# Silu signalled earlier, down weights waited for by pieces, and a shared subtraction in an eight-core two-layer kernel

## The edit

Four things move. The transfers of `w2` come in the order 4, 0, 1, 2, 3 of its pieces, and each high part of the down projection waits for the piece that it needs, where before all five were waited for ahead of the first. The semaphore `up_mm`, on which silu waits, is raised by a batch's first up projection (batch 0: by both), no longer by its routing weights; VectorE gets waits of its own, for the second up projection before its first product and for the routing weights before its second, both on `down2_mm`. Of batch 5's low part GpSimd makes the first two chunks and VectorE the last two, between batch 6's cast and batch 6's own subtraction. TensorE takes batch 5's low part in two pairs, with batch 6's high part between them.

```diff
-            for n in range(5):
-                load_next(w2[:, 5 * n:5 * n + 5, :], d["w2"][:, 5 * n:5 * n + 5, :], "ld_moe", 12 + n)
+            for n, piece in enumerate((4, 0, 1, 2, 3)):
+                rows = slice(5 * piece, 5 * piece + 5)
+                load_next(w2[:, rows, :], d["w2"][:, rows, :], "ld_moe", 12 + n)
...
             def up_first(n):
                 if n >= 2:
                     pe.wait_ge(s["moe_sil"], n - 1)
-                return up(n, w1, 0)
+                up(n, w1, 0).then_inc(s["up_mm"], 1)
 
             def up_second(n):
                 if n >= 2:
                     pe.wait_ge(s["prod_ready"], n - 1)
-                return up(n, w3, 2)
+                up(n, w3, 2).then_inc(s["down2_mm"], 1)
...
-                last.then_inc(s["up_mm"], 1)
+                last.then_inc(s["down2_mm"], 1)
...
-            def down(n, part):
+            def down(n, part, first=0, size=4):
                 r, batch = n % 2, BATCHES[n]
-                for q, ic in enumerate(batch):
+                for q, ic in list(enumerate(batch))[first:first + size]:
...
             def down_high(n):
+                pe.wait_ge(s["ld_moe"], 16 * (13 + min(max(BATCHES[n]) // 5, 3) if n else 12))
                 pe.wait_ge(s["ghi_ready"], n + 1)
                 down(n, 0)
 
             def down_low(n):
                 if n == last_batch:
-                    pe.wait_ge(s["glo_last"], 1)
+                    pe.wait_ge(s["glo_last"], 2)
...
-            pe.wait_ge(s["ld_moe"], 16 * 16)
             down_high(0)
...
             down_low(last_batch - 2)
             down_high(last_batch - 1)
-            down_low(last_batch - 1)
+            pe.wait_ge(s["glo_ready"], last_batch)
+            down(last_batch - 1, 1, 0, 2)
             down_high(last_batch)
+            pe.wait_ge(s["glo_last"], 1)
+            down(last_batch - 1, 1, 2, 2).then_inc(s["y_mm"], 1)
             down_low(last_batch)
...
                     pool.wait_ge(s["y_mm"], n - 1)
+                if n == len(BATCHES) - 2:
+                    w = 2 * P
                 tt(g16[:, r, 1, 0:w], gh1[:, r, 0:w], g16[:, r, 0, 0:w], ALU.subtract).then_inc(s["glo_ready"], 1)
...
                 else:
+                    dve.wait_ge(s["down2_mm"], 1 + (n if n < 3 else 2 * n - 1))
                     V.tensor_tensor(sa_[:, r, 0:w], sa_[:, r, 0:w], ps[:, 2 + r, 0:w], ALU.mult).then_inc(s["moe_prod"], 1)
                     dve.wait_ge(s["moe_prod"], n)
+                    dve.wait_ge(s["down2_mm"], 1 + (n + 2 if n < 3 else 2 * n))
                     V.tensor_tensor(gh1[:, r, 0:w], sa_[:, r, 0:w], ps[:, 4 + r, 0:w], ALU.mult).then_inc(s["prod_ready"], 1)
...
                 if n == len(BATCHES) - 1:
+                    V.tensor_tensor(g16[:, 1 - r, 1, 2 * P:4 * P], gh1[:, 1 - r, 2 * P:4 * P], g16[:, 1 - r, 0, 2 * P:4 * P],
+                                    ALU.subtract).then_inc(s["glo_last"], 1)
                     dve.wait_ge(s["ghi_ready"], n + 1)
```

More of the change, by code:

```diff
@@ L428, in adaln_two_layers @@
             "gg_done": "DVE: of a half the gate over the root mean square, then its silu times up",
-            "down2_mm": "PE: down projection",
+            "down2_mm": "PE: 1 down projection of the second MLP; then of the experts' batches a second up projection or routing weights, in order",
             "ln4_norm": "DVE: last layernorm",
@@ L438, in adaln_two_layers @@
             "dw_parts": "DVE: those transposed, as three bf16 parts",
-            "up_mm": "PE: a batch's first and second projection and its routing weights",
+            "up_mm": "PE: a batch's first up projection, of the first batch both",
             "moe_sil": "Act: silu of the first",
@@ L443, in adaln_two_layers @@
             "ghi_ready": "DVE: high f16 part",
-            "glo_ready": "Pool: the rest, all batches but the last",
-            "glo_last": "DVE: the rest of the last batch",
+            "glo_ready": "Pool: the rest, all batches but the last; of the last but one the first half",
+            "glo_last": "DVE: 1 the second half of the last but one batch's rest, 2 the rest of the last batch",
             "y_mm": "PE: a batch's down projection",
```

## The program it belongs to

```python
h = _layernorm(x, axis=-1) * (1 + cb) + sb
x = x + gb * _L1_ffn_ref(h, ...)

def _L1_ffn_ref(x, gate_w, w1, w2, w3, sw1, sw2, sw3):
    def _mlp(x, w1, w2, w3):
        a = jnp.dot(x, w1.T).astype(jnp.float32)
        b = jnp.dot(x, w3.T).astype(jnp.float32)
        h = (jax.nn.silu(a) * b).astype(x.dtype)
        return jnp.dot(h, w2.T)
    scores = jax.nn.sigmoid(jnp.dot(xf.astype(jnp.float32), gate_w.T))
    topv, topi = jax.lax.top_k(scores, 2)
    topv = topv / topv.sum(axis=-1, keepdims=True)
    dw = jnp.zeros((T, E), jnp.float32).at[jnp.arange(T)[:, None], topi].add(topv)
    y0 = _mlp(xf, sw1, sw2, sw3).astype(jnp.float32)
    def step(y, ws):
        e1, e2, e3, we = ws
        out = _mlp(xf, e1, e2, e3).astype(jnp.float32)
        return (y + out * we[:, None], None)
    y, _ = jax.lax.scan(step, y0, (w1, w2, w3, dw.T))
```

## Baseline

| | |
|---|---|
| time, median of 3 runs | 358.03 us (333.43 to 367.42) |
| profiled execution | 333.15 us, span 331.3 us |
| spans of the 8 cores | 329.1 to 331.3 us, granted clock 0.995 to 1.000 |
| TensorE matmul busy | 309.7 us (93%) |
| VectorE busy | 264.0 us (80%) |
| ScalarE busy | 242.6 us (73%) |
| GpSimd busy | 181.4 us (55%) |
| the experts' stage, core 0 | 307.1 to 328.2 us |

### One profiled run, no edit

How to read it: one execution, slowest core, us unless ns; L and a number is a source line. 1 busy time by engine, 2 the same in 40 slices (tenths; PEclk the granted TensorE clock), 3 DMA queues, 4 the chain that set the end, 5 groups by cost and what they waited for, 6 DMA issues and landing times.

```text
span 331.3 us, 5920 instructions; the slowest of 8 cores (329.1 to 331.3 us)
## 1 busy us (share of the span) xinstructions
PE 309.7 (93%) x2243; PEld 255.8 (77%) x2243; DVE 264.0 (80%) x433; ACT 242.6 (73%) x410; POOL 181.4 (55%) x99
## 2 busy tenths in 40 slices
PE   7999999999988999988989999999999999999995
PEld 2646579977877787768979889987887967796883
DVE  1489659988999989999998899998487666474675
ACT  3685788999999899998899699965516584244311
POOL 1021101999999999999999789890100002050142
PEclk9799999999999999999999999999999999999999
DMA  4700005625212111144172111000333444444300
GB/s 119 219 0 3 0 0 91 201 65 153 65 40 65 56 46 60 38 118 166 34 187 66 37 61 35 0 2 1 103 129 127 131 110 140 111 126 119 81 2 18
DMA packets 12412, 25.86 MB, mean 78 GB/s; under 512 B 2240, under 2 KB 2880, under 8 KB 12384
## 3 DMA queue, kind: packets, MB, share of 16 engines
q1 hardware_dynamic: 12384, 25.48, 26.2%
HBM read 25.28 MB, written 0.20 MB: 77 GB/s over the span
## 4 chain that ended last, share of the span: by engine, by line
PE 60%; ACT 20%; DVE 11%; issue 4%; DMA 2%; POOL 0%; POOLq 0%; SPq 0%; DVEq 0%; ACTq 0%
ACT sw L1407 8%; PE ps L759 8%; ACT dA_ring L1396 8%; PE ps L779 7%; DVE st_ring L1899 5%; PE ps L809 4%; PE ps L628 4%; PE ps L980 3%; DMA wcol<-in_wcol_dram 2%; PE ps L1135 2%; PE ps L692 2%; PE ps L635 2%; PE ps L570 2%; PE ps L927 2%; PE ps L757 2%
## 5 line engine op out<-in xcount | busy, mean ns | idle before, releaser
L1696 POOL TENSOR_TENSOR st_ring<-st_ring,cbc 128x2048 f32<-128x2048 f32 x31 | 141.1, 4558 | 9.2 <-DVE st_ring L1899 5.1
L1407 ACT ACTIVATE sw<-uT,bct 128x512 f32<-128x512 f32 x120 | 85.9, 716 | 8.4 <-PE ps L759 6.8
L1396 ACT ACTIVATE dA_ring<-dt_,aneg 128x512 f32<-128x512 f32 x128 | 90.8, 714 | 0.0
L1899 DVE TENSOR_TENSOR_SCAN st_ring<-dA_ring,carry,ps 128x512 f32<-128x512 f32 x64 | 78.1, 1269 | 5.3 <-ACT dA_ring L1396 2.7
L759 PE MATMUL ps<-first,sw 128*128 128x128 f32 x480 | 73.4, 276 | 6.1 <-DVE st_ring L1899 3.2
L1899 DVE TENSOR_TENSOR_SCAN st_ring<-dA_ring,ps 128x512 f32<-128x512 f32 x64 | 74.4, 1206 | 4.9 <-ACT dA_ring L1396 2.2
L779 PE MATMUL ps<-first,st_ring 128*128 128x128 f32 x480 | 70.6, 273 | 0.0
L759 PEld LDWEIGHTS ps<-first,sw 128*128 128x128 f32 x480 | 55.0, 142 | 11.8 <-DVE st_ring L1899 7.3
L779 PEld LDWEIGHTS ps<-first,st_ring 128*128 128x128 f32 x480 | 56.7, 143 | 5.1 <-issue 4.5
L1728 POOL TENSOR_TENSOR ks<-kk,wkt 128x512 f32<-128x512 f32 x1 | 1.6, 1577 | 42.2 <-ACT wkt L1557 42.2
L1742 POOL TENSOR_TENSOR g<-hT,g 128x512 f16<-128x512 f32 (+1 forms) x6 | 6.7, 1118 | 23.6 <-DVE g L2251 23.6
(11 more groups left out here) (364 smaller groups left out, 509.5 us busy)
## 6 DMA issues: line engine op xcount, KB each, us to landing
cbc<-c_rows SPq DMA_DIRECT2D x31, 256.0 KB, 3.3
w<-in_w_dram SPq DMA_DIRECT2D x8, 400.0 KB, 3.3
w<-in_w_dram SPq DMA_DIRECT2D x5, 320.0 KB, 3.0
wmix<-in_win_dram SPq DMA_DIRECT2D x2, 512.0 KB, 9.9
wg<-in_wg_dram SPq DMA_DIRECT2D x2, 512.0 KB, 4.1
wu<-in_wu_dram SPq DMA_DIRECT2D x2, 512.0 KB, 3.8
wd<-in_wd_dram SPq DMA_DIRECT2D x2, 512.0 KB, 3.7
dt_<-in_wcol_dram SPq DMA_DIRECT2D x1, 768.0 KB, 7.0
```

The lines of the kernel that those rows point to most:

```text
L1396: A(dA_ring[:, i % (2 * EC), :], dt_[:, j, half(th)], ACT.Exp, scale=aneg[:, n, j:j + 1])\
L1407: ins = A(sw[:, k % 2, c, :], uT[:, th * HC + c, :], ACT.Copy, scale=bct[:, th * HC + c, n:n + 1])
L1696: tt(states, states, over(cbc[:, k % RING, :].unsqueeze(1), [P, EC, HT]), ALU.mult).then_inc(s["cmul_done"], 1)
L1899: V.tensor_tensor_scan(st_ring[:, r, j, :], dA_ring[:, i % (2 * EC), :], ps[:, 4 + i % 3, :], first, ALU.mult, ALU.add).then_inc(s["scan_d ...
```

## Expected

TensorE was taken to set the end of the experts' stage, with a hole before it and waits at the tail. Gains of 1.0 + 0.55 = 1.55 us, counted from 333.3, gave 331.7 us, range 330.5 to 333.1.

## On the chip

About level: a run takes 0.45% less time than it did.

The changed kernel takes 331.01 us (median of 8 runs) against 333.0 us (8 runs) for the kernel before; the ratio is 0.9955, 95% interval 0.994 to 0.9969, so 1.5 us less (1.0 to 2.0).

A forecast was written before the change was run, and what follows sets the result against it.

The forecast's parts named there:

- The hole ahead of batch 1's high part: Experts' stage, before batch 1's down projection: early silu lets VectorE start at 312.78, high part at 314.7 not 315.77; gain 1.0 us.
- The tail: End of the experts' stage: the last matmul pair starts 0.5 to 0.6 us earlier, counted as 0.55 us.
- the stop ahead of batch 5's high part: Near the stage's end: batch 5's high part is ready before TensorE comes to it, 0.28 us saved.
- The shared subtraction: Batch 5's low part: GpSimd's work halves to about 0.6 us, VectorE takes on 0.43 us ahead of batch 6's subtraction.
- The wait for all down weights: Before the first down projection: hidden on core 0, on core 3 ending as late as the silu chain; adds nothing itself.
- The other side: VectorE's two serial subtractions, waits and shared port end the tail 1.5 us later, weight transfers land late: 334.0 us.

## Looking back

### Why the prediction was right

The forecast was 331.7 us, 1.6 us less than before. Measured were 331.01 us, 1.5 us less by the ratio of the undisturbed runs, and inside the experts' stage 1.64 us less on every core. The stage here is the stretch on one core from the start of the last part of the routing weights to the start of VectorE's first operation behind the last matmul.

The main cause is the earlier signal for silu. In the changed kernel the stage takes 14.10 us against 15.74 before; with silu alone put back to wait for the second up projection and the routing weights, all else as changed, it took 15.81 to 15.83 us on all eight cores. With the early silu as the only change it took 13.99 to 14.00 us on the three cores that did not wait for the down weights, and the kernel's ratio to the one before was 0.9951 (0.9916 to 0.9986).

Point by point:

- The hole ahead of batch 1's high part. The prediction took silu out of the chain and started VectorE's 1.93 us right behind the routing parts, with TensorE arriving at about the same time, for 1.0 us. Measured 0.99 us: 3.33 us after the last routing part before, 2.34 after. TensorE then ran on without a stop until the tail, as assumed.
- The tail. The prediction had 0.55 us, and 0.65 us came (1.64 less 0.99). That the size is near is partly luck, for the parts were not as counted. The term for the stop ahead of batch 5's high part was too small: 0.28 us, read as TensorE's idle time, whose start is a modelled end of a pipelined matmul. By the starts, the high part had come 0.88 us behind the start of batch 4's four low matmuls (325.87 less 324.99); four of them take 0.44 us when the next follows at once (316.21 less 315.77), so the stop cost 0.44 us. The start-to-start distance was the figure to use.
- The shared subtraction. The prediction got the other half of the tail's gain from it: GpSimd's work halved, for 0.43 us more of VectorE's. In fact it is a small loss. With the subtraction given back to GpSimd whole the stage took 13.99 to 14.00 us, 0.10 us less than as changed, and the tail gained 0.76 us instead of 0.65. What shortened the wait for GpSimd was its earlier start: it began 0.14 us behind batch 4's low matmuls (322.68 against 322.54), where before it was 0.90 (325.89 against 324.99), because batch 5's high part was ready earlier. That too is the early silu. Its whole 1.15 us then leave TensorE 0.32 us of shown waiting instead of 0.62, while the extra subtraction stands in VectorE's row, which sets the end when the work is split.
- The wait for all down weights. The step that failed is "it adds nothing of its own". Beside the late silu that held: four cores of the kernel before waited 0.32 to 0.85 us for the transfer, and their stage was as long as that of the other four, 15.73 to 15.77 us. Once silu is early nothing hides the wait. With the old order and the one wait put back in the changed kernel, seven of eight cores took 14.69 to 18.05 us for the stage instead of 14.10, and with the early silu alone five of eight took 14.49 to 15.06 us. In these traces, waiting by pieces saves a core up to 1.1 us, and 3.95 us on the worst core seen. The sum was right because the change holds both parts.
- The other side, 334.0 us through two subtractions in series and late transfers, did not come: the two start 0.33 us apart, and no core waits for w2. The meeting of the two engines even eased. Batch 6's cast of 128x256 took 0.56 us when it ran into GpSimd's whole subtraction before, 0.35 us when it overlapped only its end (subtraction given back whole), and 0.29 us behind the halved one. In both cases of overlap the cast ended 0.14 to 0.15 us after GpSimd's subtraction did (327.19 against 327.05, 323.98 against 323.83). The Trainium skill (Advanced Engine Details and Errata, VectorE Performance Modes) says that GpSimd and VectorE's two-port modes block each other; these durations agree.

Left open is the worth of the pieces in a timed comparison. With the old order and the one wait put back the changed kernel had one run, 333.58 us, against 331.01; and the ratio of the early silu alone, 0.9951, does not differ from that of the whole change, 0.9955, within their intervals. The pieces' worth rests on the stage in one profiled execution of each kernel.

### What to carry to other kernels

Signal a consumer at the last instruction whose result it reads, not at the end of the producer's group: here ScalarE needed only the first of three products of TensorE, and moving its signal was worth all of the stage's gain on cores that had their weights. When a hole has two causes of about the same length, removing one shows the other, so look per core at what else ends in that hole before calling a wait free; here the transfer's wait cost nothing before and 1.06 us on one core of the kernel with the early silu alone. And judge a split of work between two engines in the schedule that the rest of the change makes, as half a subtraction moved to the engine that sets the end cost 0.10 us.

### What the runs showed of the hardware

TensorE's clock fell to half after a stop of 2.16 us, but the length of a stop alone does not say when it falls. In the run with the old order of the down weights and one wait for all, core 4 stood still for that long; the granted clock went from 1.00 to 0.50 (1.2 GHz) within the microsecond in which it resumed, sixteen up matmuls took 1.71 us instead of 0.89, and the clock was back at 1.00 some 3.4 us later, 1.62 us of time lost beyond the wait. Stops of up to 0.93 us in the same stage of the other cores showed no such loss: their stages are longer by their wait alone. Against a rule by the stop's length stand the first microseconds of the kernel before. Core 3 stood still for 2.32 us there and kept its clock, with nine matmuls of 512 columns in 2.12 us behind the stop, just as on core 0 behind a stop of 0.38 us:

```profile
9.28 2.12 PE L565 MATMUL ps<-zero 128*128 128x512 bf16 x9 [2.32 <-DMA cx<-in_cx_dram]
```

```profile
7.43 2.12 PE L565 MATMUL ps<-zero 128*128 128x512 bf16 x9 [0.38 <-DMA cx<-in_cx_dram]
```

And core 0, which after these nine matmuls had sixteen of one column and a single stop of 0.36 us, fell to 0.50 all the same, between 11 and 12 us of its span. TensorE by stretches: us, busy (instructions), granted clock, DMA share, GB/s.

```profile
11.00:12.00 1.00, 1.00 (x10) 0.89 0.78 250
12.00:13.00 1.00, 1.00 (x7) 0.50 1.03 416
```

It lost 1.59 us by it: from the first matmul of L570 to that of L628 it took 5.44 us (9.90 to 15.34), core 3 3.85 us (11.23 to 15.08). Core 6 fell in the same way and no other core of that execution did. This is 300 us ahead of the change, and it is why core 0 was the slowest: 331.3 us against core 3's 331.0. The Trainium skill (TensorE: Matmul & The Clock Gate, Part 1: The HAM clock gate) tells of the same two levels, with idleness leading to the lower one. The traces agree on the levels; which idleness lowers the clock these runs leave open.

A second semaphore wait ahead of an instruction on the critical chain seems not to be free: with silu put back late by a second wait, silu followed the spread matmuls' start by 0.49 us instead of 0.43, and TensorE's high part of batch 1, which has had two waits since the change, followed the cast's start by 0.57 us instead of 0.48. That is 0.06 and 0.09 us, together the 0.15 us by which that high part started later than in the kernel before (3.48 against 3.33 us into the stage); it fits that the whole stage was 0.07 us longer. No run changed the number of waits alone.
